# A 16-image metaformer block: another order at the seam of two steps, outputs in three steps, a prologue spread over the engines

### Which function is being tuned?

```python
x = x + depthwise3x3(ln_c(x), sign(w))              # convolution with 9 taps of -1 or 1
t = t + moe_ffn(ln_t(t))                            # 4 experts, hidden 384, gelu, top 2 of a softmax gate
x = x + box_ratio(ln_c(x))                          # box sums over 5 columns and 20 channels
t = t + bitlinear(gelu(bitlinear(ln_t(t), W1)), W2) # sign weights, maxima over groups of 3 images
```

### What does the change do?

At the seam, PE transposes the gates one chunk later and adds both expert biases one chunk later; ACT makes the padded image's copies and the gates' copy ahead of layer norm 4. The outputs of a group are scaled, clipped, added and stored one per step. Three steps more are written out ahead of the loop, which makes one pass fewer. In the prologue PE computes four of the nine taps of the first convolution with diagonal matrices, PE also multiplies zeros at two places, the signs of the binary weights come from one activation with scale and bias, and the splitting of the weights moves from POOL to DVE.

```diff
 # PE, step
                 chunks(0, 1)
-                if doing_m:
-                    pe.wait_ge(gstack_steps, 2 * n + 2)
-                    nc.tensor.transpose(aux[1][0:CH, 0:TP], gstack[:, :], ident[0:TP, 0:TP]).then_inc(gatesT_ready, 1)
 ...
                 chunks(1, 2)
+                if doing_m:
+                    pe.wait_ge(gstack_steps, 2 * n + 2)
+                    nc.tensor.transpose(aux[1][0:CH, 0:TP], gstack[:, :], ident[0:TP, 0:TP]).then_inc(gatesT_ready, 1)
 ...
+                    pe.wait_ge(groupsums_copied, 1)
+                    group_means()
+                    pe.wait_ge(diag_set, 1)
+                    pe.wait_ge(xpad_ready, 2)
+                    first_conv_products(0)
+                    first_conv_products(1)
+                chunks(2, 3)
                 if doing_m:
                     pe.wait_ge(gatesT_copied, n + 1)
 ...
                     expert_bias(0, 1)
-                chunks(2, 3)
+                chunks(3, 4)
 ...
                     expert_bias(1, 2)
-                chunks(3, 4)
 ...
+            pe.wait_ge(warm_set, 1)
+            keep_warm(9)
 # ACT, step
-                if doing_c:
-                    ln_apply(4, x3[sd], u2, d, 0, 4)
                 chunks(0, 1)
+                if doing_a:
+                    pad(0, 0)
+                chunks(1, 2)
                 if doing_m:
                     act.wait_ge(gatesT_ready, n + 1)
                     nc.scalar.copy(gatesT[:, :], aux[1][0:CH, 0:TP]).then_inc(gatesT_copied, 1)
                 if doing_a:
-                    pad(0, 0)
-                chunks(1, 2)
-                if doing_a:
                     pad(1, 2)
+                if doing_c:
+                    ln_apply(4, x3[sd], u2, d, 0, 4)
 ...
+                chunks(2, 3)
                 if doing_c:
                     ln_apply(4, x3[sd], u2, d, 4, TILES)
-                chunks(2, 4)
+                chunks(3, 4)
 ...
-                if has_out(n, j, steady) and doing_m:
-                    y2_scale(1)
+                if doing_m:
+                    for group, i in out_images(n, j, g, steady):
+                        if i < GROUP - 1:
+                            y2_scale(group, i)
 # all engines: which outputs a step makes
+        def out_images(n, j, g, steady):
+
+            if not steady and n >= IMAGES:
+                return [(out_group(n, j, g, steady), i) for i in range(GROUP)]
+            if not steady and n < 1 + 2 * GROUP:
+                return []
+            return [(g - 3, 2) if j == 0 else (g - 2, j - 1)]
 # DVE, step and prologue
+                if not steady and n == -1:
+                    conv_taps(0, 0, FIRST_TAPS)
+                    dve.wait_ge(conv_steps, FIRST_TAPS)
+                    for h in range(2):
+                        dve.wait_ge(conv_rest_ready, h + 1)
+                        v.tensor_tensor(conv[:, hcols(h)], conv[:, hcols(h)], hp[h][0:CH, 0:hwidth(h)],
+                                        ALU.add).then_inc(conv_steps, FIRST_REST)
 ...
-            for k in range(HCH):
-                v.tensor_scalar(fw1_raw[:, k, :], fw1_raw[:, k, :], rowsum1[:, k:k + 1], None, ALU.subtract)
-            v.tensor_scalar(fw2_raw[:, :], fw2_raw[:, :], rowsum2[:, 0:1], None, ALU.subtract).then_inc(set_dve, 1)
 # POOL, prologue
-            gp.tensor_tensor(fw1_raw[:, :, :], fw1_raw[:, :, :],
-                             kst[:, C_M1:C_M1 + HCH].unsqueeze(2).to_broadcast([128, HCH, CH]), ALU.mult).then_inc(set_pool, 1)
 ...
-            gp.tensor_tensor(w1l[:, :, :], w1_raw[:, :, :], w1h[:, :, :].bitcast(F32), ALU.subtract).then_inc(set_pool, 1)
```

More of the change, by code:

```diff
@@ L115, in wait @@
         self.eng.wait_ge(self.sem, self.base + self.n)
-CONST_LOADS, FW_LOADS, WEIGHT_LOADS = 2, 3, 6
+CONST_LOADS, FW_LOADS, W1_LOADS, WEIGHT_LOADS = 2, 3, 4, 2
+FIRST_TAPS = 5
+FIRST_REST = 2
 GATE_COLS = TILES * EXPERTS
@@ L156, in metaformer @@
         taps = sb("taps", [CH, TAPS])
+        diag = sb("diag", [CH, TAPS - FIRST_TAPS, CH])
+        warm = sb("warm", [TP, 448])
         gw_raw = sb("gw_raw", [KROW, EXPERTS])
@@ L254, in metaformer @@
         fw_loaded = sem("binary_weights_loaded")
+        w1_loaded = sem("w1_loaded")
         loaded = sem("weights_loaded")
         rows_set = sem("rows_set")
-        set_act, set_dve, set_pe, set_pool = (sem(f"setup_{e}") for e in ("act", "dve", "pe", "pool"))
+        warm_set = sem("warm_set")
+        u_rows_set = sem("u_rows_set")
+        tap_signs = sem("tap_signs")
+        diag_set = sem("diag_set")
+        signs_ready = sem("signs_ready")
+        signsT_ready = sem("signsT_ready")
+        signs_copied = sem("signs_copied")
+        w1h_set = sem("w1h_set")
+        w1l_set = sem("w1l_set")
+        gws_set = sem("gws_set")
+        means_ready = sem("means_ready")
+        conv_rest_ready = sem("conv_rest_ready")
+        b2_zeroed = sem("b2_zeroed")
+        rowsums_ready = sem("rowsums_ready")
+        groupsums_ready = sem("groupsums_ready")
+        groupsums_copied = sem("groupsums_copied")
+        group_means_ready = sem("group_means_ready")
+        bias_high_ready = sem("binary_bias_high_ready")
+        bias_low_ready = sem("binary_bias_low_ready")
         x_loaded = [sem(f"x_loaded{i}") for i in range(GROUP)]
@@ L367, in out_group @@
             return g - 1 if not steady and n == LAST + 2 else g - 2
+        def out_images(n, j, g, steady):
[4 more added lines that the diff above has]
+            return [(g - 3, 2) if j == 0 else (g - 2, j - 1)]
         def run_steps(eng, step):
-            for n in range(-1, 2 * GROUP - 1):
+            for n in range(-1, 3 * GROUP - 1):
                 step(n, n % GROUP, n // GROUP, False)
-            with eng.Fori(1, GROUPS - 1) as g:
+            with eng.Fori(2, GROUPS - 1) as g:
                 for j in range(GROUP - 1, 2 * GROUP - 1):
@@ L389, in step @@
                     sp.dma_start(tok[(j + 2) % GROUP][:, :, :], x_v[n + 2]).then_inc(x_loaded[(j + 2) % GROUP], 16)
[L390 to L394, removed]
+                for group, i in out_images(n, j, g, steady):
+                    sp.wait_ge(out_done[i], group + 1)
+                    sp.dma_start(out_v[group * GROUP + i], y2[i][:, :, :]).then_inc(y2_free[i], 16)
                 if not steady and n == IMAGES:
@@ L408, in _ @@
             sp.dma_start(fb1_raw[CH:KROW, :], fb1.rearrange("(o h) -> o h", o=1)).then_inc(fw_loaded, 16)
[L409 to L412, removed]
+            sp.dma_start(w1_raw[0:CH, :, :], w1.rearrange("e d h -> d e h")).then_inc(w1_loaded, 16)
+            sp.dma_start(w1_raw[CH:KROW, :, :], b1.rearrange("(o e) h -> o e h", o=1)).then_inc(w1_loaded, 16)
+            sp.dma_start(gw_raw[0:CH, :], gate_w).then_inc(w1_loaded, 16)
+            sp.dma_start(gw_raw[CH:KROW, :], gate_b.rearrange("(o e) -> o e", o=1)).then_inc(w1_loaded, 16)
             sp.dma_start(w2s[:, :, :, :].rearrange("p e k d -> p (e k) d"),
@@ L415, in _ @@
             sp.dma_start(fb2s[:, :], fb2.partition_broadcast(TP)).then_inc(loaded, 16)
-            sp.wait_ge(rows_set, 1)
+            sp.wait_ge(b2_zeroed, 1)
             for copy in range(3):
@@ L440, in _, with keep_warm, group_sums @@
[L440 to L444, removed]
+            def keep_warm(count):
+                for i in range(count):
+                    mm(yp[1][0:CH, 0:448], warm[:, 0:CH], warm[:, :], start=True, stop=True)
+            def group_sums():
+                for k in range(HCH):
+                    member = kst[:, C_SG1 + k * (GROUPS + 1):C_SG1 + (k + 1) * (GROUPS + 1)]
+                    mm(hp[2][0:GROUPS + 1, 0:1], member, rowsum1[:, k:k + 1], start=(k == 0), stop=(k == HCH - 1))
+                mm(hp[2][0:CH, 1:2], kst[0:CH, C_SG2:C_SG2 + CH], rowsum2[:, :], start=True, stop=True).then_inc(groupsums_ready, 1)
@@ L446, in binary_signs, with group_means @@
+            def group_means():
+                for o in range(HCH):
+                    last = mm(hp[2][:, 4 + o:5 + o], kst[0:GROUPS + 1, C_GS1 + o * 128:C_GS1 + (o + 1) * 128], groupsum1[:, :],
+                              start=True, stop=True)
+                last.then_inc(group_means_ready, 1)
             def binary_signs():
-                pe.wait_ge(set_pool, 2)
+                pe.wait_ge(signs_ready, 1)
                 for k in range(HCH):
-                    nc.tensor.transpose(aux[1][0:CH, k * 128:(k + 1) * 128], fw1_raw[:, k, :], ident)
+                    nc.tensor.transpose(hp[2][0:CH, k * 128:(k + 1) * 128], fw1_raw[:, k, :], ident)
@@ L451, in binary_signs @@
                 for k in range(HCH):
-                    last = nc.tensor.transpose(hp[2][:, k * CH:(k + 1) * CH], fw2_raw[:, k * 128:(k + 1) * 128],
+                    last = nc.tensor.transpose(yp[0][:, k * CH:(k + 1) * CH], fw2_raw[:, k * 128:(k + 1) * 128],
                                                ident[0:CH, 0:CH])
[L454 to L457, removed]
@@ L458, in binary_signs, with first_conv_products @@
```

(172 more changed lines are left out.)

20 lines of the change are left out of this document (removed).

### What did one profiled run look like?

The page is one execution under the profiler, slowest core; times in us unless marked ns, Lnnn a source line. Parts: engine busy times, 40 slices in busy tenths (PEclk is TensorE's granted clock), DMA queues, the critical chain, the costliest instruction groups (busy, mean ns, idle before and its releaser), DMA issues.

```text
span 854.8 us, 17974 instructions
## 1 busy us (share of the span) xinstructions
PE 766.6 (90%) x6299; PEld 733.2 (86%) x6299; DVE 696.8 (82%) x1775; ACT 550.9 (64%) x1435; POOL 185.1 (22%) x171
## 2 busy tenths in 40 slices
PE   2299999999899999999899999989999998999873
PEld 1199989999898989898798989879898997999773
DVE  4766888988989888888888888888888889856665
ACT  4065667676859586777658677665867767585640
POOL 7212131313131121303112030321203022210200
PEclk9999999999999999999899999989999999999786
DMA  6000000000000000000100000010000001000012
GB/s 141 0 1 2 1 15 2 15 2 15 1 16 1 16 1 2 15 2 17 44 16 1 2 15 1 18 44 14 4 2 16 1 16 43 2 1 1 1 43 58
DMA packets 29601, 13.00 MB, mean 15 GB/s; under 512 B 28893, under 2 KB 29374, under 8 KB 29503
## 3 DMA queue, kind: packets, MB, share of 16 engines
q1 hardware_dynamic: 29502, 11.74, 5.8%
HBM read 6.92 MB, written 4.82 MB: 14 GB/s over the span
## 4 chain that ended last, share of the span: by engine, by line
PE 65%; DVE 17%; ACT 8%; issue 5%; DMA 2%; POOL 1%; SPq 0%; DVEq 0%; ACTq 0%; POOLq 0%
PE yp L494 22%; PE hp L472 6%; PE aux L547 6%; PE hp L473 6%; PE hp L474 6%; PE aux L509 5%; PE aux L515 4%; DVE den L1132 3%; DVE conv L1013 3%; PE aux L463 2%; PE aux L541 2%; ACT u L837 2%; ACT xn L837 2%; PE aux L542 2%; DVE ln_st L976 2%
## 5 line engine op out<-in xcount | busy, mean ns | idle before, releaser
L494 PE MATMUL yp<-w2s,h 128*112 128x96 f32 x2688 | 325.7, 262 | 4.0 <-issue 2.8
L770 ACT ACTIVATE h<-hp 128x448 f32<-128x448 f32 (+1 forms) x384 | 191.9, 500 | 195.9 <-PE hp L474 192.3
L494 PEld LDWEIGHTS yp<-w2s,h 128*112 128x112 f32 x2688 | 307.4, 179 | 9.9 <-issue 3.5
L1353 POOL TENSOR_TENSOR ln_rstd<-ln_var,minus_half 112x7 f32<-112x7 f32 x63 | 113.3, 1799 | 422.9 <-DVE ln_var L990 422.8
L472 PE MATMUL hp<-uh,w1h 97*128 97x448 f32 (+1 forms) x384 | 165.1, 430 | 0.0
L1013 DVE SCALAR_TENSOR_TENSOR conv<-xpad,taps,conv 96x784 f32<-96x784 f32 x128 | 136.6, 1067 | 3.5
L473 PE MATMUL hp<-ul,w1h 97*128 97x448 f32 (+1 forms) x384 | 132.6, 345 | 0.0
L474 PE MATMUL hp<-uh,w1l 97*128 97x448 f32 (+1 forms) x384 | 132.2, 344 | 0.0
L781 ACT ACTIVATE part<-yp,gates 112x96 f32<-112x96 f32 x448 | 117.0, 346 | 0.6 <-PE yp L494 0.6
L1098 DVE TENSOR_TENSOR tok<-tok,part 112x384 f32<-112x384 f32 (+1 forms) x128 | 67.5, 527 | 50.0 <-ACT part L781 49.2
L474 PEld LDWEIGHTS hp<-uh,w1l 97*128 97x128 f32 x384 | 73.2, 191 | 3.3
(11 more groups left out here) (151 smaller groups left out, 1194.1 us busy)
## 6 DMA issues: line engine op xcount, KB each, us to landing
tok<-in_x_dram SPq DMA_DIRECT2D x16, 294.0 KB, 3.0
out_dram<-y SPq DMA_DIRECT2D x15, 294.0 KB, 3.3
w_raw<-in_L_ffn_w_dram SPq DMA_DIRECT2D x1, 576.0 KB
w2s<-in_L_ffn_w_dram SPq DMA_DIRECT2D x1, 576.0 KB
kst<-in_const_dram SPq DMA_DIRECT2D x1, 531.0 KB, 4.2
b_raw<-in_L_ffn_b_dram SPq DMA_DIRECT2D x21, 1.5 KB
out_dram<-x SPq DMA_DIRECT2D x1, 294.0 KB, 2.8
fw_raw<-in_L_ffn_W_dram SPq DMA_DIRECT2D x2, 144.0 KB
```

The costliest lines, as they stand in the source:

```text
L494: last = mm(yp[seg % 2][0:TP, i * CH:(i + 1) * CH], hbuf[k % 4][:, i * TP:(i + 1) * TP], w2s[:, e, c, :], start=(c == 0 and i == 0), stop= ...
L770: nc.scalar.activation(hbuf[k % 4][:, 0:wd], hp[k % 3][:, 0:wd], ACT.Gelu).then_inc(gelu_done, 1)
L1353: gp.tensor_tensor(rstd[k][:, :], var[k][:, :], minus_half[:, :], ALU.pow).then_inc(rstd_ready[k], 1)
```

### What were the times without the change?

| what | value |
|---|---|
| time, median of 3 runs | 854.26 us (852.34 to 855.17) |
| profiled execution, its own time | 856.54 us |
| its span | 854.8 us |
| mean granted TensorE clock | 0.973 |
| busy: PE, PEld, DVE | 766.6, 733.2, 696.8 us |
| busy: ACT, POOL | 550.9, 185.1 us |
| 0 to 45 us: PE, DVE, ACT, POOL busy | 12.0, 27.8, 10.6, 22.8 us |
| 390 to 540 us: PE, DVE, ACT, POOL busy | 141.9, 130.7, 103.7, 32.6 us |
| 800 to 855 us: PE, DVE busy | 36.2, 35.0 us |

### Faster or slower?

The kernel now needs 3.9% less time.

The changed kernel takes 819.75 us (818.79 to 821.87, 4 runs) against 853.3 us of the kernel before on the same chip: ratio 0.9611, 95% interval 0.9579 to 0.9643. That is 33.5 us faster; the time lies 15 us under the forecast (835) and 3 us under the lower end of the range (823).

A forecast was written before the change was run, and what follows sets the result against it. TensorE was taken to bound the kernel's middle, so gains come only from its stalls there and the prologue. 854.3 us less 10 (prologue) and 9 (seams) was forecast as 835 us, range 823 to 846.

The forecast's parts named there:

- what the seams give back: Seams: VectorE, busy for 130 of 150 us, and layer norm 4 return much of the gain as new waits; 9 us counted.
- the stalls at the seams: Seams: TensorE's waits, 10.8 + 3.5 us for the gates' copy, 5.6 us for VectorE's bias addition; with clock 25 us at most.
- the price of the clock: Seams: after a stall eight products on xn took 1.78 us against 0.77 later, some 2 to 3 us each time.
- the way to slower that the prediction named: Seams: later bias addition makes VectorE late with xn in 14 steps, +21 against -10 us, 865 us; chance of slower 0.07.
- The prologue: Ahead of the main stream: convolution's transposes at 20 instead of 31.2 us, what follows stays 12.5 us; 10 us counted.
- a slip into new waits: Prologue: some of the 11 us gained is lost in new waits, leaving 10 us.
- TensorE's four taps: Prologue: four convolution taps run on TensorE beside VectorE's five, 3 us, twice that at the lower clock.
- The stretched taps: Prologue: nine VectorE taps lose 5 us, one 4.08 us long, supposedly to GpSimd's weight preparation, which the change takes off GpSimd.

### Why the prediction fell 15 us short

The direction was right and so were most of the places, the sizes were not. A step here runs from one gate's tanh on ScalarE to the next, and the seam is its first few chunks. Kernels that add one part after another to the kernel before (854.83 us) measured the change: with three more steps written out ahead of a shorter loop 851.69 us (3.1 us won), with the outputs one per step besides 841.05 (10.6 more), with the seam's new order besides 828.33 (12.7 more), and the whole change 819.75 (8.6 more by the medians, 7.3 by the two ratios to the kernel before, 0.9697 and 0.9611). So the main cause of the result is the seam between two steps: its order and the spread outputs together won 23.3 us.

**The step that failed: what the seams give back.** The prediction priced the stalls at the seams and the clock that falls after them at some 25 us at most, and then let VectorE and layer norm 4 take back "much of it" as new waits, counting 9 us. The runs show 23.3 us, nearly all of it. In the traces PE's waits at the seams for the gates' copy (14.3 us), for VectorE's bias addition (5.6 us) and for the stacked gates from GpSimd (4.2 us) are gone. The prediction had not priced the last of these; the seam's new order alone removes it, the spread outputs alone do not. The new waits are small: 2.2 us for layer norm 4 in nine waits at the seams, and 2.6 us more than before for the convolution, 1.1 us of these in the first step. VectorE busy for 130 of 150 us, the ground for the discount, was an average: the wait for its bias addition stood behind one step in three, where a group's three outputs were made at once, and with the outputs one per step it was gone from PE's list. No run spread the outputs' work of VectorE, ScalarE and GpSimd apart from each other. Ordinary steps went from 47.59 and 48.35 us to 46.94 and 47.09, and of the three steps behind a group's outputs (54.50, 54.32 and 50.77 us) two went to 48.14 and 46.85 us; the third holds a jump of the loop and stayed at 54.07. A smaller error lies in the price of the clock: it set eight products that took 1.78 us against 0.77, but right behind a wait, as those stood, the same eight take 0.98 us in the same trace when the clock has not fallen.

**One of the two parts alone.** With the new order at the seam alone the kernel won 10.3 us (interval 5.7 to 13.3), with spread outputs already in place 12.7 us; the times do not tell these apart. The traces do: alone, the new order made the waits for VectorE's bias addition longer, 9.5 us in three instead of 5.6 us, and the step behind the last outputs 52.22 us instead of 50.77. This is the way to slower that the prediction named, a later bias addition; it appears only at the seams behind three outputs at once, and the change removes these.

**A term was missing: the loop's jump back.** The change writes three steps more ahead of the loop, and so makes one pass fewer. The prediction gave that no price. Alone it won 3.1 us (interval 0.8 to 5.1): the step that lost its jump went from 54.50 to 50.68 us. At a jump PE stands 1.2 to 1.6 us in the kernel before with nothing that releases it, VectorE comes late behind it, and the granted clock falls (0.63 in one stretch of 6 us). The Trainium skill, in "Runtime: NRT & Kernel Launch", section "Instruction fetch mechanics", says that instructions are fetched ahead in sequence only, so that a taken branch out of the current pages stalls until its target is fetched. The trace agrees as far as it goes: with every step written out, the waits and the fall of the clock at that place are gone.

**The prologue: right in its sum, and partly lost elsewhere.** Forecast were 11 us for an earlier convolution (start 2 us sooner, five taps on VectorE beside four on TensorE, none stretched), less a slip into new waits, so 10 us. The convolution's transposes came at 19.1 us against the 20 forecast, and the first gate came 12.8 us sooner: no slip there. TensorE's four taps took 5.5 us where 3 were counted, just hidden beside VectorE's, which ran from 13.53 to 18.33 us. What follows the transposes' start took 11.8 us instead of 12.5, because two groups of four products on PE took 0.56 and 0.60 us instead of 0.87 and 0.99. TensorE's taps now run ahead of the first group and multiplied zeros ahead of the second; no run leaves either out, so their share of this is not shown. At the end only 8.6 us had arrived, mostly because the changed kernel's one remaining jump got dearer: its step takes 54.07 us, with the old prologue 49.71. Without a loop, new and old prologue stand 14.1 us apart (814.5 and 828.61 us). Why the jump costs more behind the new prologue stays open: the waits at it are 1.67 and 2.56 us instead of 1.25 us, but no run moved the code without changing the work.

**The stretched taps.** The prediction blamed GpSimd for a tap of 4.08 us where most take 1.04. In the trace of before, that tap runs from 19.65 to 23.73 us, and GpSimd's subtraction for the low weights from 18.69 to 22.89 us; the next tap, of 2.26 us from 23.76 us on, overlaps GpSimd's next pass:

```profile
18.69 4.20 POOL L1415 TENSOR_TENSOR w1l<-w_raw,w1h 97x1536 fp32r<-97x1536 f32 x1
22.98 2.21 POOL L1419 TENSOR_TENSOR b2d<-b_raw,b2d 28x672 fp32r<-28x672 f32 x1
```

The same two taps take 4.08 and 2.26 us beside the same two passes in all five other kernels with the old prologue. In the changed kernel GpSimd is idle there and all taps after the first take 1.04 us. The Trainium skill, in "GPSIMD Engine Reference", section "Key points", says that GpSimd shares its access to SBUF with VectorE and contends with VectorE instructions that read two SBUF inputs, as a tap does; the trace agrees, though no run put that GpSimd work back alone.

### What carries over to other kernels?

Price a stall on the limiting engine in full, with the fall of the clock behind it, and take from it only waits that you can name in the neighbouring rows: here a busy share of 87% on another engine was no ground for halving it. When the place of work is changed at a seam, look for work bunched behind one step in several; there the new order alone gave a part of its gain back as a longer wait. And where a program has a loop, look at the step that holds the jump back; writing out the last loop was worth another 5.3 us in the changed kernel, and nothing in the one with the old prologue.

### What did the runs show of the hardware beyond that?

A jump back had no fixed price: by its step's time against the same step written out it cost 5.9 us in the changed kernel (54.07 against 48.16) and 1.6 us in the kernel with the old prologue (49.71 against 48.14), though the work behind both is the same. In the five kernels that have a loop and the old prologue each of the seven jumps shows one wait of PE that nothing in the profile ends, 1.09 to 1.58 us; only the changed kernel shows two at one jump, 1.67 and 2.56 us. Nor did a wait of PE always cost clock: after the same 2.0 us wait in the first step the granted clock over 45 to 60 us was 1.00 in the changed kernel and 0.77 in the one without a loop, and that step took 37.72 and 40.43 us.
